# Last head group of a fused attention kernel: tile 1's outputs cut in three pieces each, and a bias added in halves

### Which function is being tuned?

```python
# per batch element: x is 256 x 256, ctx_2048 is 1601 x 256
x = x + L0_xattn(layernorm(x), ctx)      # 8 groups: 2 self heads and 2 cross heads each (1601 keys)
x = x + (layernorm(x) @ factors summed over 8) / sqrt(8) + bias
x = x + L1_xattn(layernorm(x), ctx)      # linear attention, 16 heads, 64 relu features
# L1_ffn on x' = layernorm(x):
z = x' @ ternary_quant(W_syn).T + b_syn  # 256 x 1024
thresh = top_k(z, 102)[-1]               # per row
hidden = where(z >= thresh, relu(z), 0)
x = x + layernorm(x' + hidden @ ternary_quant(W_out).T + b_out) * gamma + beta
```

### What does the change do?

`output_tile` takes a range of key tiles in place of a half. The output of head 2 for tile 1 is computed in pieces of 5, 3 and 5 key tiles (before: 6 and 7), that of head 3 in pieces of 4, 6 and 3 (before: 6 and 7). The first piece of head 2 now stands between the two parts of the last unit's turning. The middle piece of head 2 and the last piece of head 3 each stand right behind a `turn_tile(0)`. `last_scores` signals after each 512 columns, and `biased` adds the bias in two halves of 512 columns, each behind its own signal, for both row tiles.

```diff
--- before.py
+++ after.py
@@ -1020,20 +1020,19 @@
 
             own = [(pM, m_free), (pO, o_free)]
 
-            def output_tile(h, s, part=None):
+            def output_tile(h, s, t0=0, t1=TT):
 
                 U = LAST * UNITS + 1 + HPG * s + h - 2
-                if part != HALF[1]:
+                if t0 == 0:
                     for b in range(2):
                         pe.wait_ge(t_free[b], turned_at[U, b])
                 bank, free = output_bank(LAST, h, s)
-                if part != HALF[1]:
+                if t0 == 0:
                     reuse(free)
-                tiles = {HALF[0]: range(0, TT // 2), HALF[1]: range(TT // 2, TT)}.get(part, range(TT))
                 product(bank[:, s * P:s * P + P], [(v32[0:tile_rows(t), LAST % VALUES, t, :],
                                                     pT_cross[0:tile_rows(t), h - 2, t, s * P:s * P + P])
-                                                   for t in tiles], first=part != HALF[1], last=part != HALF[0])
-                if part != HALF[0]:
+                                                   for t in range(t0, t1)], first=t0 == 0, last=t1 == TT)
+                if t1 == TT:
                     pe.wait_ge(diag_ready, 2 * HPG * LAST + U % UNITS)
                     pe.matmul(bank[:, S + s * P:S + s * P + P], ones[:], diag[:, 2 * (h - 2) + s, :], start=True, stop=True,
                               skip_group_check=True).then_inc(o_full, 1)
@@ -1097,8 +1096,8 @@
                 pe.wait_ge(syn_ready, 1)
                 pe.wait_ge(xT_ready[s], seen.next(xT_ready[s]))
                 for c in range(2):
-                    i = product(pS[:, 2 * s + c, :], [(xT[:, k, s * P:s * P + P], syn_sb[:, k, 512 * c:512 * c + 512]) for k in range(KC)])
-                i.then_inc(z_full, 1)
+                    product(pS[:, 2 * s + c, :], [(xT[:, k, s * P:s * P + P], syn_sb[:, k, 512 * c:512 * c + 512])
+                                                  for k in range(KC)]).then_inc(z_full, 1)
 
 
             pe.wait_ge(early_in, 16 * NEARLY)
@@ -1211,16 +1210,18 @@
             pe.wait_ge(fac_ready, 1)
             by_tokens(0, fac_sb)
             turn(STEPS - 1, 0)
+            output_tile(2, 1, 0, 5)
             turn(STEPS - 1, 1)
-            output_tile(2, 1, HALF[0])
             turn_tile(0)
+            output_tile(2, 1, 5, 8)
             queries(0)
-            output_tile(2, 1, HALF[1])
+            output_tile(2, 1, 8, TT)
             query_features(0)
-            output_tile(3, 1, HALF[0])
+            output_tile(3, 1, 0, 4)
             numerators(0)
-            output_tile(3, 1, HALF[1])
+            output_tile(3, 1, 4, 10)
             turn_tile(0)
+            output_tile(3, 1, 10, TT)
             by_tokens(0, small_sb[:, 1])
             project_tile(LAST - 1, 1)
             project_tile(LAST, 1)
@@ -1698,8 +1699,10 @@
                 dve.drain().then_inc(xT_ready[1], 1)
 
             def biased(s):
-                dve.wait_ge(z_full, s + 1)
-                dve.tensor_tensor(z[:, s, :], flat(pS[:, 2 * s:2 * s + 2, :]), b_syn_rows[:], ALU.add)
+                for c in range(2):
+                    half = slice(512 * c, 512 * c + 512)
+                    dve.wait_ge(z_full, 2 * s + c + 1)
+                    dve.tensor_tensor(z[:, s, half], pS[:, 2 * s + c, :], b_syn_rows[:, half], ALU.add)
                 dve.drain()
 
             def hidden(s, least):
```

### Where does the old version spend its time?

One profiled execution on the slowest core, in us unless ns is written; L12 is line 12 of the kernel. 1 busy time (PEld: TensorE's weight loads), 2 busy tenths in 40 slices (PEclk: granted clock), 3 DMA queues, 4 the chain that ended last, 5 costly groups with the idle time before them and its releaser, 6 DMA issues.

```text
span 615.2 us, 11038 instructions; the slowest of 8 cores (608.5 to 615.2 us)
## 1 busy us (share of the span) xinstructions
PE 530.7 (86%) x3586; PEld 402.0 (65%) x3586; DVE 417.2 (68%) x1214; ACT 404.4 (66%) x792; POOL 264.0 (43%) x465
## 2 busy tenths in 40 slices
PE   1897989989899999999899899999998968787756
PEld 0365868566787777778777678778785857352224
DVE  3856652488679688777778877956757883537963
ACT  2382455467767857866876774785687746588780
POOL 2000145329746826726744864674681211125100
PEclk9995999799999999999999999999998999878998
DMA  8102002000200200200110010010153000000000
GB/s 253 62 2 103 2 12 93 2 2 0 104 1 2 104 1 2 102 1 2 33 73 1 0 36 1 2 36 1 59 190 138 1 1 2 1 1 0 1 0 17
DMA packets 5752, 22.16 MB, mean 36 GB/s; under 512 B 1216, under 2 KB 2368, under 8 KB 4288
## 3 DMA queue, kind: packets, MB, share of 16 engines
q1 hardware_dynamic: 5168, 20.88, 9.8%
q10 hardware_dynamic: 528, 0.59, 0.3%
HBM read 21.21 MB, written 0.26 MB: 35 GB/s over the span
## 4 chain that ended last, share of the span: by engine, by line
issue 27%; PE 23%; ACT 17%; DVE 11%; POOL 7%; POOLq 6%; DVEq 4%; ACTq 3%; DMA 1%; SPq 0%
PE pS L864 9%; PE pM L864 7%; ACT pT_cross L701 4%; POOL kx L465 4%; ACT xp L641 4%; PE pO L864 4%; DVEq L1371 3%; ACTq L644 2%; DVE bnst_k L1357 2%; POOLq L476 2%; POOLq L474 2%; ACT stage L607 2%; ACT nat L579 2%; DVE w16m L1346 1%; PE pT L1155 1%
## 5 line engine op out<-in xcount | busy, mean ns | idle before, releaser
L864 PE MATMUL pO<-pT_cross,v 128*128 128x256 f32 (+3 forms) x442 | 93.2, 362 | 0.0
L455 POOL TENSOR_SCALAR nat<-nat,minus_n,rstd_n 128x128 f32<-128x128 f32 x184 | 85.8, 482 | 4.4 <-issue 4.4
L579 ACT ACTIVATE nat<-pM,gsp 128x256 f32<-128x256 f32 x82 | 36.1, 461 | 68.9 <-PE pM L864 67.1
L864 PEld LDWEIGHTS pO<-pT_cross,v 128*128 128x128 f32 (+1 forms) x442 | 76.1, 191 | 8.0
L864 PE MATMUL pS<-kx,qk 128*128 128x512 f16 (+1 forms) x384 | 71.5, 336 | 7.2 <-POOL kx L465 4.7
L968 PE MATMUL pT<-ident,xp 128*128 128x128 f32 (+1 forms) x480 | 65.3, 275 | 3.5 <-ACT pT_cross L579 2.0
L864 PEld LDWEIGHTS pS<-kx,qk 128*128 128x128 f16 x384 | 35.1, 99 | 44.9 <-POOL kx L465 6.7
L641 ACT ACTIVATE xp<-pS,nmx,expscale 128x1601 f32<-128x1601 f32 x32 | 54.0, 1687 | 13.6 <-DVE nmx L1268 13.5
L1370 DVE TENSOR_REDUCE mx<-pS 128x1 f32<-128x1601 f32 x32 | 58.1, 1815 | 7.1 <-PE pS L864 7.0
L968 PEld LDWEIGHTS pT<-ident,xp 128*128 128x128 f32 (+1 forms) x480 | 54.9, 142 | 6.1 <-issue 2.6
L864 PE MATMUL pM<-w16m,ctx_space 128*128 128x256 f16 (+1 forms) x456 | 56.8, 273 | 1.5 <-ACT stage L607 1.2
(11 more groups left out here) (296 smaller groups left out, 1166.5 us busy)
## 6 DMA issues: line engine op xcount, KB each, us to landing
wraw<-wg SPq DMA_DIRECT2D x8, 1024.0 KB, 6.0
wraw<-wp SPq DMA_DIRECT2D x8, 512.0 KB, 6.5
nat<-factors SPq DMA_DIRECT2D x1, 2048.0 KB, 9.7
nat<-ctx_t SPq DMA_DIRECT2D x2, 800.5 KB, 9.5
w16m<-wsyn SPq DMA_DIRECT2D x1, 1024.0 KB, 6.5
w16m<-wout SPq DMA_DIRECT2D x1, 1024.0 KB, 9.5
stage<-w_small ACTq DMA_DIRECT2D x1, 512.0 KB, 5.6
wraw<-w_small SPq DMA_DIRECT2D x2, 256.0 KB, 10.1
```

The lines of the kernel that those rows point to most:

```text
L455: i = pool.tensor_scalar(rows_[:, r, :], rows_[:, r, :], minus_n[:, r:r + 1], rstd_n[:, r:r + 1], ALU.add, ALU.mult)
L579: return act.activation(o, i, ACT.Copy, scale=scale)
L864: i = pe.matmul(o, a, b, start=first and n == 0, stop=last and n == len(pairs) - 1, skip_group_check=lax)
```

### What were the times without the change?

| | |
|---|---|
| Time, median of 3 runs | 618.66 us (616.21 to 619.35) |
| The profiled execution's own time | 617.68 us |
| Its span on the slowest core, core 2 | 615.2 us (other cores 608.5 to 611.4) |
| Busy: PE, DVE, ACT, POOL | 86%, 68%, 66%, 43% of the span |
| Turned tiles of the last unit begin on PE | 501.15 us |
| `last_scores(0)` begins on PE | 522.51 us |
| `biased(0)` begins on DVE | 527.69 us |
| First counting round begins on ACT | 530.51 us |

### Faster or slower?

Run time stayed within half a per cent, down by 0.45%.

The kernel after took 616.62 us (median of 20 runs, 611.50 us the lowest) beside 619.21 us of the kernel before (median of 20). The ratio is 0.9955, 95% interval 0.9933 to 0.9977: a gain of 2.8 us, between 1.4 and 4.1. Three of the 20 executions of the kernel after were in a slower state, with a lower granted clock on one die, and the ratios and mean spans here leave such runs out. The profiled execution took 613.01 us, with spans of 607.5 to 610.8 us on its eight cores.

The account below looks back on a forecast made before the run. The prediction took TensorE, in order and nearly full with three short waits, to set the pace in the last group where the change acts; 1.4 + 0.6 = 2.0 us off 618.66 us gave 616.7 us, between 614.9 and 618.8 us.

Parts of the forecast that it names:

- Tile 1's outputs, cut in pieces and put into TensorE's waits, bring tile 0 forward by 1.4 us: Last group, TensorE: pieces fill three waits totalling 2.08 us; tile 0's output product, residual and last scores begin about 1.4 us earlier.
- The waits of 0.60 and 0.51 us: TensorE waiting for ScalarE's copy of the transposed rows, ahead of the queries and the output product; three key tiles cover each.
- the 0.97 us: TensorE's wait for VectorE to free the bank of turned tiles; five key tiles of about 0.25 us each cover it.
- the 0.4 us foreseen: Idle time left ahead of tile 0's transposition, as its normalised rows are only ready at about 504.8 us.
- Adding the bias in two halves gives 0.6 us: Behind the last scores: the first bias half runs under the last four products, taking about 0.6 us off the path.
- Both lie on the path to the end: ScalarE's first counting round waits for tile 0's keys, 31 rounds run without gap, VectorE waits 4.99 us for the last.
- Behind the counting nothing changes: After the last counting round: an unstated assumption; the forecast sum has no term there.
- The sum: Whole kernel: 1.4 + 0.6 = 2.0 us gained, from 618.66 to 616.7 us.
- The danger named, a half-speed stretch at one more place: TensorE's clock on the path: 3 to 5 us more, ending near 620.5 us; slower by over 0.5% had chance 0.05.

### Why was the prediction right in its time, and which of its steps missed?

The predicted 616.7 us, with 614.9 to 618.8 us around it, met 616.62 us, a ratio of 0.9955. The closeness of the two is luck. A gain of 2.0 us was forecast, all of it on tile 0's way to the counting rounds, and 2.8 us were measured (1.4 to 4.1), from a kernel before that now took 619.21 us and not 618.66 us. Two shares carry the gain: about 1.3 us come from the shorter way to the counting, which was named, and about 1.0 us from a better clock of TensorE behind the counting, which was not.

- **Tile 1's outputs, cut in pieces and put into TensorE's waits, bring tile 0 forward by 1.4 us.** The waits of 0.60 and 0.51 us did go; of the 0.97 us, cores at full clock kept 0.32 us, and 0.35 us of idle time is new behind it, near the 0.4 us foreseen. With the pieces alone, the stretch from the second to the third transposition of tile 0's rows took 9.28 us in place of 10.43 us, 1.15 us less; 0.22 and 0.11 us of it are given back behind the third transposition, where the last three key tiles and the row sum stand in the way, as foreseen. The first stretch is where the size missed. At full clock it took 5.94 us in place of 6.78 us, a gain of 0.84 us. But on most cores TensorE stood at half clock there, and the first five key tiles then left no slack for it: 7.38 us in place of 6.98 to 7.29 us with one half-speed stretch, and about 8.5 us in place of 8.18 us with a stretch twice as long. So the pieces gave 1.65 us on cores at full clock (28.60 for 30.25 us to the first count) and about 0.5 us on the others. The prediction took its rows from one core that had no half-speed stretch there.
- **Adding the bias in two halves gives 0.6 us.** It gave 0.54 us on cores at full clock: the last scores to the first count took 6.00 us for 6.53 us. That is read from the traces; with the halves alone the kernel took 617.95 us, a ratio of 0.9993 (0.9963 to 1.0022), too near 1 to show it in the time.
- **Both lie on the path to the end.** They do. The 31 counting rounds took 67.2 us in every kernel, and after the change VectorE still waited at least 4.2 us for the last of them on every core. Over 32 cores of four profiles with neither part of the change the way to the count took 30.84 us, over 16 cores of two profiles with both 29.56 us: 1.28 us less (standard error about 0.3 us by the scatter of the cores), not 2.0.
- **Behind the counting nothing changes.** This was taken for granted by the sum, and it is the step that failed. The tail, from VectorE's first step behind the last counting round to its last instruction, fell from 15.32 to 14.31 us (means of eight cores), since the 16 matmuls of the last output projection of tile 1, the first work of TensorE behind the counting, took 5.2 to 5.4 us on all eight cores in place of 6.3 to 6.6 us on seven of eight before. With TensorE kept busy up to them in the kernel before, by six products whose result nothing reads, they took 3.69 us and the tail 12.7 us, so their clock is the cause of their length. With TensorE kept busy in both kernels, the change was worth 1.0 us of mean span (standard error 0.4) in place of 2.3 us; 0.2 us were lost there to extra products that ended late on three cores.
- **The sum.** 1.28 and 1.01 us make 2.29 us; the mean span fell by 2.35 us (612.32 to 609.97 us). The prediction had 1.4 and 0.6 us, all ahead of the count, and came out near the same total by an overestimate of the one share and the lack of the other. That the two shares add up so well is partly chance too: the runs of the two kernels were taken at different times, the kernel before differed by 0.6 us between two sets of its own runs, and the tail of the kernel after is known from one execution.
- **The danger named, a half-speed stretch at one more place.** It went the other way, and a stretch there cost 1.5 us, not 3 to 5 us. Before, core 2, the slowest, ran half of its last scores at half clock: 5.18 us from their start to the bias for 3.71 us on the seven others. Most of its lateness lay ahead of the change: it came to the first transposition at 498.80 us, the others between 493.19 and 496.57 us. Among kernels without the pieces, 7 of the 10 cores that kept the full clock in the earlier stretch were hit in the last scores; with the pieces, none of 7. Three of these seven were the slowest of their runs (615.2, 619.0 and 614.6 us), so this may add to the gain of the slowest core; the counts are too few to give it a size.

What stays open: why the tail's stretch at half clock lay better in all eight cores of the kernel after. The idle time doesn't decide it: with 3.0 to 3.1 us of it the product took 5.1 us on some cores and 6.7 us on another. Each part alone gave the shorter product on some cores only (four and three of eight). So the better clock behind the counting is shown to be worth 1.0 us in that execution, but that the change brings it about each time is not shown. Also open is whether the change has a hand in the half-speed stretch of about 7 us, twice the common length, around the first transposition, seen on 9 of 24 cores with the pieces and on 5 of 40 without; in the kernel after it began at about 492.75 us on core 0, while the first product that differs began at 498.97 us.

### What carries over to other kernels?

Cut an accumulation into pieces and put them into the waits of an in-order engine, but count them at half clock too: a piece that fits a wait at full speed delays the next step on the path when TensorE is slow, and here the gain of the pieces fell from 1.65 to about 0.5 us on such cores. Read rows from several cores before summing durations, as one core can be the one with another clock. When a chain ends in an idle TensorE followed by a long product, look at the granted clock there first: six products in the idle time, 5.3 us of work nobody reads, were worth 2.6 us per core.

### What did the runs show of the hardware that was not expected?

- Stretches at half clock moved between cores of one execution of one program, and between runs: the first stretch of the changed path took 6.78, 6.98 to 7.29 or 8.18 us in the kernel before, by the number of its products at half clock.
- The same 16 products took 3.69, 5.1 to 5.4, or 6.0 to 6.7 us, by how much of them fell into the stretch at half clock. Idle times ahead of them from 3.0 to 6.3 us came with either of the two longer times.
- Two extra products of 512 columns in fp32 show as four matmuls and took 1.88 us, not the 0.9 us expected; six show as twelve and took 5.32 us.
